# A routed mixture-of-experts kernel with a second set of open pages: 160 pages in 80 pairs in place of 144 in 72

**Trace summary.** One profiled execution on the slowest core, in us unless ns is written; L12 is line 12 of the kernel. 1 busy time (PEld: TensorE's weight loads), 2 busy tenths in 40 slices (PEclk: granted clock), 3 DMA queues, 4 the chain that ended last, 5 costly groups with the idle time before them and its releaser, 6 DMA issues.

```text
span 441.8 us, 10001 instructions
## 1 busy us (share of the span) xinstructions
PE 301.0 (68%) x3107; PEld 244.8 (55%) x3107; DVE 308.3 (70%) x977; ACT 251.5 (57%) x462; POOL 268.9 (61%) x278
## 2 busy tenths in 40 slices
PE   0256288785878989881079999889989998951110
PEld 0243166553567878771069978677777777730000
DVE  3988989878687587771024433698989898986445
ACT  0773088873676767571048877777777777631000
POOL 2003447777777777777810007777777777777773
PEclk9996679898999999997569999999999999976555
DMA  7999459964586888853266669999999999876553
GB/s 229 315 345 327 159 155 357 358 230 166 179 273 193 259 258 270 251 172 108 95 211 188 181 200 236 385 327 332 346 331 337 334 330 353 268 217 188 174 153 103
DMA packets 88675, 109.27 MB, mean 247 GB/s; under 512 B 9649, under 2 KB 78002, under 8 KB 88626
## 3 DMA queue, kind: packets, MB, share of 16 engines
q1 hardware_dynamic: 74656, 74.47, 52.6%
q0 software_dynamic: 12288, 33.57, 23.0%
q10 hardware_dynamic: 1682, 0.59, 0.5%
HBM read 55.91 MB, written 52.69 MB: 246 GB/s over the span
## 4 chain that ended last, share of the span: by engine, by line
PE 15%; DVE 13%; POOL 9%; issue 9%; DMA 4%; SPq 1%; ACT 1%; POOLq 0%; DVEq 0%; ACTq 0%
POOL xn_parts L639 7%; PE bank L851 6%; DVE xn_parts L1583 4%; PE bank L873 3%; PE bank L657 2%; DMA w_stage<-x_slots 2%; POOL x_slots L620 2%; DVE mix_sb L1560 2%; DMA xn_parts<-y_slots,slot_u 2%; DVE sh_silu L1546 2%; PE bank L864 1%; DVE mix_sb L1568 1%; DVE sh_h L1538 1%; DVE xn_f L1532 1%; PE bank L949 1%
## 5 line engine op out<-in xcount | busy, mean ns | idle before, releaser
L620 POOL DMA_INDIRECT x_slots<-xn_parts,slot_u x128 | 130.5, 1019 | 84.8 <-DVE slot_u L1254 36.1
L639 POOL DMA_INDIRECT xn_parts<-y_slots,slot_u x128 | 131.8, 1030 | 80.9 <-issue 74.2
L851 PE MATMUL bank<-w_all,xn_f 128*128 (+1 forms) x864 | 107.9, 275 | 3.8 <-issue 2.7
L851 PEld LDWEIGHTS bank<-w_all,xn_f 128*128 128x128 f16 x864 | 81.2, 98 | 17.6 <-issue 7.6
L1860 ACT ACTIVATE xn_f<-bank 128x1024 f16<-128x1024 f16 x72 | 73.3, 1018 | 24.8 <-PE bank L657 24.8
L1532 DVE SCALAR_TENSOR_TENSOR xn_f<-bank,xn_f 128x256 f32<-128x256 f32 x72 | 30.3, 422 | 81.4 <-ACT xn_f L1868 81.1
L1884 ACT ACTIVATE y_ring<-bank 128x512 f32<-128x512 f32 x72 | 43.0, 597 | 34.3 <-PE bank L873 31.5
L873 PE MATMUL bank<-w_all,sh_silu 128*128 (+1 forms) x432 | 61.4, 278 | 0.0
L657 PE MATMUL bank<-ident_h,w_stage 128*128 128x128 f16 x576 | 44.4, 220 | 25.0 <-DMA w_stage<-x_slots 24.0
L657 PEld LDWEIGHTS bank<-ident_h,w_stage 128*128 128x128 f16 x576 | 38.2, 98 | 27.4 <-DMA w_stage<-x_slots 24.7
L1583 DVE SCALAR_TENSOR_TENSOR xn_parts<-xn_parts,topk_w 128x256 f32<-128x256 f32 x90 | 38.6, 476 | 6.7 <-DMA xn_parts<-y_slots,slot_u 6.7
(11 more groups left out here) (215 smaller groups left out, 449.7 us busy)
## 6 DMA issues: line engine op xcount, KB each, us to landing
w_stage<-x_slots SPq DMA_DIRECT2D x72, 256.0 KB, 4.6
y_slots<-y_ring SPq DMA_DIRECT2D x72, 256.0 KB
x_slots<-zero_h SPq DMA_DIRECT2D x10, 1024.0 KB, 9.0
x_ring<-in_x SPq DMA_DIRECT2D x32, 256.0 KB, 5.3
w_stage<-in_w13t SPq DMA_DIRECT2D x17, 256.0 KB, 5.1
x_ring<-in_x SPq DMA_DIRECT2D x8, 512.0 KB, 7.5
out<-mix_sb SPq DMA_DIRECT2D x15, 256.0 KB, 4.6
w_stage<-in_w2t SPq DMA_DIRECT2D x17, 128.0 KB, 5.4
```

The source lines that it names most:

```text
L620: eng.indirect_dma_start(out=x_slots, out_offset=bass.IndirectOffsetOnAxis(ap=slot_u[:, n * TOPK + k:n * TOPK + k + 1], axis=0), in_=xn_pa ...
L639: eng.indirect_dma_start(out=fin_y[:, r, j, k, :], out_offset=None, in_=y_slots[0:2 * READY_PAIR[c] * P, :], in_offset=bass.IndirectOffset ...
L851: mm = eng.matmul(gu[:, j * 2 * F:(j + 1) * 2 * F], xg_T[:, n % 2, ((j * 2 + px) * KD + k) * P:((j * 2 + px) * KD + k + 1) * P], weights_o ...
```

**Starting point.**

| | before |
|---|---|
| time, median of 3 executions | 443.52 us (443.23 to 445.08) |
| the profiled execution: its own time / its span in the profile | 443.58 us / 441.8 us |
| PE, PEld (its weight loads) busy | 301.0 us (68%), 244.8 us (55%) |
| DVE (VectorE) busy | 308.3 us (70%) |
| ACT (ScalarE) busy | 251.5 us (57%) |
| POOL (GpSimd) busy | 268.9 us (61%) |
| POOL in the 128 scatters (L620) / the 128 gathers (L639) | 130.5 us / 131.8 us |
| DMA | 109.27 MB, 247 GB/s over the span |

**Computes.**

```python
x  = L0_attn_x                                   # (2, 2048, 256)
xn = _layernorm(x)
# s: state h_t = tanh(h A^T + u_t) of 16 values, out projection, sigmoid gate, residual
s  = _L0_attn_ref(xn, ...)
# g: 16 experts, top 4 of each token, 256 -> 2 x 128 -> 256, and one shared expert
scores = sigmoid(xt @ gate_w.T);  _, idx = top_k(scores + gate_b, 4)
w = scores[idx] / sum(scores[idx]) * 2.5
for e in range(16):
    y += comb[:, e, None] * ((silu(xt @ w1[e].T) * (xt @ w3[e].T)) @ w2[e].T)
y += shared_expert(xt)
g  = silu(y)
out = x + s * g
```

**Change tried.** Phase 1 no longer fills up the open pages of phase 0. Each of the first two phases has a set of 16 open pages of its own: pages 0 to 15 close with phase 0, and pages 64 to 79 take the rest of phase 1 and are filled up by phase 2. The pairs are now the 16 of phase 0's full pages, the 8 of its open pages, 8 full ones and 8 open ones of phase 1, and 40 of the last phase: 80. `PHASE_PAIR`, the pairs whose loads wait for a further phase's scatters, goes from [0, 16, 24] to [0, 24, 32]. The zero fill of pages has 12 pieces in place of 10. The slot arithmetic of phase 1 becomes that of phase 0 (`pages_full`, called for both, with `room_open` in place of `room_first` and `room_second`).

The last 67 scatters follow the half pairs at 1.25 to a half pair (1.65 before). The gathers begin at half pair 72 (74 before), at 1.05 to a half pair for 48 of them, and the other 80 from half pair 119 on at 1.4 (all at 1.3 before); gathers that fall behind the last half pair follow one another freely. The twelve units that VectorE sums beside the pairs stand at pairs 40 to 77.

```diff
-PAGES = MAIN_PAGES + EXPERTS
+PAGES = MAIN_PAGES + 2 * EXPERTS
...
-    OPEN_AT = KNOWN[1]
-    PAIRS = [*range(E, E + OPEN_AT, 2), *range(0, E, 2), *range(E + OPEN_AT, PAGES, 2)]
+    OPEN = [0, E + KNOWN[1]]
+    PAIRS = [*range(E, E + KNOWN[0], 2), *range(0, E, 2), *range(E + KNOWN[0], PAGES, 2)]
     NPAIR = len(PAIRS)
-    PHASE_PAIR = [0, KNOWN[0] // 2, KNOWN[1] // 2]
-    FILL_PIECES = [(first, first + 8) for first in range(E + KNOWN[1], PAGES, 8)]
-    FILLED_AHEAD = (0, 4, len(FILL_PIECES))
+    PHASE_PAIR = [0, (E + KNOWN[0]) // 2, (E + KNOWN[1]) // 2]
+    FILL_PIECES = [(first, first + 8) for first in range(OPEN[1], PAGES, 8)]
+    FILLED_AHEAD = (0, 6, len(FILL_PIECES))
...
-    READY_PAIR = [PHASE_PAIR[2] + EXPERTS // 2 if (c + 1) * 2 <= TILE0[1] else
-                  EXPERTS // 2 + CHOICES * max(TILE0[2], BT * -(-(c + 1) * 2 // BT)) // 2 for c in range(NT // 2)]
+    READY_PAIR = [PHASE_PAIR[2] if (c + 1) * 2 <= TILE0[1] else
+                  E + CHOICES * max(TILE0[2], BT * -(-(c + 1) * 2 // BT)) // 2 for c in range(NT // 2)]
...
-    PER_HEAD_STEP, PER_HALF_SCATTER, PER_HALF_GATHER = 1.4, 1.65, 1.3
+    PER_HEAD_STEP, PER_HALF_SCATTER, PER_HALF_GATHER = 1.4, 1.25, (1.05, 1.4)
...
-    SCATTER_HALF, GATHER_HALF = 5, 74
+    SCATTER_HALF, GATHER_HALF, EARLY_GATHERS = 5, (72, 119), 48
...
-        UNIT_PAIR = tuple(40 + 3 * c for c in range(12))
+        UNIT_PAIR = (40, 44, 47, 51, 55, 59, 63, 66, 69, 71, 74, 77)
...
             def beside_gather(i):
-                h = GATHER_HALF + int(i / PER_HALF_GATHER)
+                late = i >= EARLY_GATHERS
+                h = GATHER_HALF[late] + int((i - late * EARLY_GATHERS) / PER_HALF_GATHER[late])
                 if h <= 2 * NPAIR:
                     half_pair(h)
...
-            def pages_first():
...
-            def room_first():
...
-            def pages_second():
...
-            def room_second():
...
+            def pages_full(phase):
+                base, end = (0, PAGE0[SECOND_GROUP])[phase], page_end[:, phase, :]
+                f, rows, open_at = new_pages[phase], full_rows[phase], open_row[phase]
...
+            def room_open():
...
```

More of the change, by code:

```diff
@@ L69, in recurrent_gated_moe @@
     phase_of_group = {g: 0 if g < SECOND_GROUP else 1 if g == SECOND_GROUP else 2 for g in range(NGRP)}
-    PAGE0 = {g: 9 if g == SECOND_GROUP else 30 + 12 * (g - SECOND_GROUP - 1) for g in (SECOND_GROUP, *LAST_GROUPS)}
+    PAGE0 = {g: 7 if g == SECOND_GROUP else 16 + 12 * (g - SECOND_GROUP - 1) for g in (SECOND_GROUP, *LAST_GROUPS)}
     SLOT_STEPS = [9 if g == SECOND_GROUP else 6 for g in range(NGRP)]
     SLOT0 = [sum(SLOT_STEPS[:g]) for g in range(NGRP)]
-    READY_PAIR = [PHASE_PAIR[2] + EXPERTS // 2 if (c + 1) * 2 <= TILE0[1] else
-                  EXPERTS // 2 + CHOICES * max(TILE0[2], BT * -(-(c + 1) * 2 // BT)) // 2 for c in range(NT // 2)]
+    READY_PAIR = [PHASE_PAIR[2] if (c + 1) * 2 <= TILE0[1] else
+                  E + CHOICES * max(TILE0[2], BT * -(-(c + 1) * 2 // BT)) // 2 for c in range(NT // 2)]
     WG, W2 = KD * 2 * F, D
@@ L224, in recurrent_gated_moe @@
         idx_h = sb("idx_h", [P, GT, TOPK], f16)
-        iota_e, open_row = sb("iota_e", [P, E], f16), sb("open_row", [P, E])
+        iota_e = sb("iota_e", [P, E], f16)
+        open_row = [sb(f"open_row{i}", [P, E]) for i in range(2)]
         place = sb("place", [P, 2])
@@ L229, in recurrent_gated_moe @@
         chosen_any = sb("chosen_any", [P, NT, E], f16)
-        NREG = 3 + len(LAST_GROUPS)
-        count_i, pages_i = sb("count_i", [P, 2, E], i32), sb("pages_i", [P, 2, E], i32)
+        NREG = 2 + len(LAST_GROUPS)
+        count_i, pages_i = sb("count_i", [P, E], i32), sb("pages_i", [P, E], i32)
         page_end = sb("page_end", [P, NREG, E])
-        new_pages = [sb(f"new_pages{i}", [P, 2, E]) for i in range(2 + len(LAST_GROUPS))]
+        new_pages = [sb(f"new_pages{i}", [P, E]) for i in range(2 + len(LAST_GROUPS))]
         room = [sb(f"room{i}", [P, E]) for i in range(2 + len(LAST_GROUPS))]
         row_at = [sb(f"row_at{i}", [P, E]) for i in range(2 + len(LAST_GROUPS))]
-        full_rows, first_row, jump_0 = sb("full_rows", [P, E]), sb("first_row", [P, E]), sb("jump_0", [P, E])
+        full_rows, first_row, open_jump = ([sb(f"{k}{i}", [P, E]) for i in range(2)]
+                                           for k in ("full_rows", "first_row", "open_jump"))
         over, left = sb("over", [P, E]), sb("left", [P, E])
-        part, room_2 = sb("part", [P, E]), sb("room_2", [P, E])
-        start_1, jump_1, jump_2 = sb("start_1", [P, E]), sb("jump_1", [P, E]), sb("jump_2", [P, E])
-        moved, moved_2 = sb("moved", [P, E]), sb("moved_2", [P, E])
+        start_1, jump_1, moved = sb("start_1", [P, E]), sb("jump_1", [P, E]), sb("moved", [P, E])
         passed, passed_n = sb("passed", [P, NREG, E]), sb("passed_n", [P, 1])
@@ L557, in _ @@
                      allow_small_or_imprecise_dtypes=True).then_inc(iota_set, 1)
-            eng.iota(open_row[:, :], pattern=[[P, E]], base=0, channel_multiplier=0,
-                     allow_small_or_imprecise_dtypes=True).then_inc(iota_set, 1)
+            for i in range(2):
+                eng.iota(open_row[i][:, :], pattern=[[P, E]], base=OPEN[i] * P, channel_multiplier=0,
+                         allow_small_or_imprecise_dtypes=True).then_inc(iota_set, 1)
             eng.iota(place[:, :], pattern=[[KNOWN[1], 2]], base=E, channel_multiplier=1,
@@ L664, in x_transpose_part @@
                     eng.wait_ge(slots_made, SECOND_GROUP + 1)
-                    eng.wait_ge(page_step, PAGE0[SECOND_GROUP] + 17)
+                    eng.wait_ge(page_step, PAGE0[SECOND_GROUP] + 8)
                 if b:
@@ L752, in gates @@
                     eng.wait_ge(slots_made, len(FIRST_GROUPS))
-                    eng.wait_ge(page_step, 8)
+                    eng.wait_ge(page_step, 7)
                     eng.wait_ge(experts_step, 1)
@@ L812, in load_experts @@
             def load_experts(b0):
-                t = min(t for t in range(NPHASE) if b0 < E + KNOWN[t])
+                at_ = b0 - E if b0 < OPEN[1] else b0 - 2 * E
+                t = min(t for t in range(NPHASE) if at_ < KNOWN[t])
                 eng.wait_ge(experts_step, t + 1)
-                at_ = b0 - E
                 values = nc.values_load_multi_w_load_instructions(
@@ L822, in weights_of @@
             def weights_of(b, first, end):
-                if b < E:
-                    return w_all[:, b, first:end]
+                for opened in OPEN:
+                    if opened <= b < opened + E:
+                        return w_all[:, b - opened, first:end]
                 return w_all[:, bass.ds(expert_value[b], 1), first:end]
@@ L846, in pair_up @@
                     b = PAIRS[n] + j
-                    if b >= E and b % VL == 0:
+                    if b % VL == 0 and not any(opened <= b < opened + E for opened in OPEN):
                         load_experts(b)
@@ L1094, in choose @@
                 choose_marks(g)
-            def pages_first():
[L1098 to L1104, removed]
-                eng.wait_ge(zeroed, 6)
[L1106 to L1113, removed]
@@ L1115, in room_first @@
-            def room_first():
-                eng.wait_ge(page_step, 7)
-                eng.scalar_tensor_tensor(out=room[0][:, :], in0=full_rows[:, :], scalar=float(P), in1=count_cols(0),
+            def pages_full(phase):
+                base, end = (0, PAGE0[SECOND_GROUP])[phase], page_end[:, phase, :]
+                f, rows, open_at = new_pages[phase], full_rows[phase], open_row[phase]
+                eng.wait_ge(counted, phase + 1)
+                if phase:
+                    eng.wait_ge(page_step, base)
+                eng.tensor_scalar(count_i[:, :], count_cols(phase), 0.0, None, ALU.add).then_inc(page_step, 1)
+                eng.wait_ge(page_step, base + 1)
+                eng.tensor_scalar(pages_i[:, :], count_i[:, :], 7, None, ALU.arith_shift_right).then_inc(page_step, 1)
+                eng.wait_ge(page_step, base + 2)
+                eng.tensor_copy(f[:, :], pages_i[:, :]).then_inc(page_step, 1)
+                eng.wait_ge(zeroed, 6)
+                eng.wait_ge(page_step, base + 3)
+                eng.tensor_tensor_scan(end, f[:, :], zero_e[:, :], page_end[:, 0, E - 1:E] if phase else float(E),
+                                       ALU.add, ALU.add).then_inc(page_step, 1)
+                eng.tensor_scalar(rows[:, :], f[:, :], float(P), None, ALU.mult).then_inc(page_step, 1)
+                eng.wait_ge(page_step, base + 5)
+                eng.scalar_tensor_tensor(out=open_jump[phase][:, :], in0=end, scalar=-float(P), in1=open_at[:, :],
+                                         op0=ALU.mult, op1=ALU.add).then_inc(page_step, 1)
+                eng.scalar_tensor_tensor(out=first_row[phase][:, :], in0=end, scalar=float(P), in1=rows[:, :],
+                                         op0=ALU.mult, op1=ALU.subtract).then_inc(page_step, 1)
```

(66 more changed lines are left out.)

**Forecast.** Bounds: TensorE's 22.6 us wait for the last scatter and GpSimd's 128 gathers. Half pair 119 near 314 us, 106 us of gathers, 7.8 us of tail, with 1.8 us span-to-time against 2 us of clock: 428 us, 420 to 437.

**Effect.** The edit saved 2.1% of the run time.

The kernel after (below also just "after") takes 433.75 us (median of 9 executions, 431.68 to 436.21) against 443.38 us before (10 executions): the ratio is 0.9787, with a 95% interval of 0.9758 to 0.9817, so 9.6 us less. The interval lies clear of 1, and on both sides of 0.98.

The account below looks back on a forecast made before the run.

Parts of the forecast that it names:

- Eight pairs fit into the wait: TensorE ahead of the pair needing all scatters: eight added pairs cost 25 us, as much as the wait; pair 32 near 226 us.
- The gain is in the gathers: GpSimd's gathers: start near 238 us, four pairs after the one needing all scatters, where they started 13 pairs after it.
- The first gather near 238 us: Start of GpSimd's gathers: four pairs after pair 32 starts near 226 us, so near 238 us.
- Half pair 119: Second gather stretch: reached near 314 us (226 + 27.5 x 3.2), then 80 gathers at 1.33 us, 106 us, to 420 us.
- the clock term: TensorE's clock, no longer dropped by a long idle stretch, may return 2 us.
- The pairs with sums and gathers beside them at about 3.3 us: Pairs with sums beside them: 3.3 us instead of about 3.4, with gathers at 2.1 to a pair instead of 2.6.
- the 1.8 us between span and time: End of the kernel: 1.8 us added between the end of the span and the measured time.
- The two added fill pieces and the shorter slot arithmetic: Head of the kernel: 2.1 MB of added fill writes cost 0 to 2 us, shorter slot arithmetic returns as much.
- The way to end slower: Scatters held back by DMA queues or schedule: over 20 us wait stays, all shifts 25 us, about 453 us; slower 0.04.

**Why the prediction was right in its direction and 6 us short.**

The forecast was 428 us, 420 to 437; measured are 433.75 us, against 443.38 us before.

The main cause, outright: before, TensorE stood still for 22.6 us ahead of the pair whose pages need the last scatter. After, eight pairs that need only the earlier phases run in that time, the wait is 3.6 us, and the rest of the pairs ends about 3 us later than it did (the last pair's input copy starts at 384.1 us against 380.8 us, with 80 pairs in place of 72). Because the rows of tiles 0 to 11 lie in pages that are now through by pair 31, at the restart (the point at which TensorE goes on with the first pair that needs all scatters) and no longer eight pairs behind it, GpSimd's chain of 128 gathers, which sets the end, can start earlier. With such a wait put back (25.7 us, ahead of pair 24), the scatters at their old pace and everything else kept, the kernel took 454.9 us, 21 us above after; with the wait filled but the gathers and sums on the old schedule, moved on by the eight pairs, it took 435.6 us. So the filled wait brings most of the gain, 7.8 of 9.6 us by the medians, and the new schedule at most the other 1.9 us, which the intervals cannot tell from nothing.

Point by point:

- *Eight pairs fit into the wait, and pair 32, the first that needs all scatters, starts near 226 us.* Right: its input copy starts at 225.7 us. The last 67 scatters came about 1.3 us apart before and after, and the last one went out 1.0 us later than before although they were spread over more pairs.
- *The gain is in the gathers, which start some 27 us earlier.* Only in part: they started 20.6 us earlier, but with the first gather only 7.0 us earlier than before, on the old schedule moved on by eight pairs, the time was within 2 us of after. The rest of the earlier start ran into the next limit.
- *The first gather near 238 us, four pairs behind pair 32.* It went at 244.1 us. Half pair 72, at which the schedule lets it go, was reached at about 236 us, but a gather of tiles 0 to 11 also needs pair 31's result stored, and that store was issued at 239.3 us only. This 6 us cost nothing by itself, since another limit held the end.
- *Half pair 119, at which the schedule lets the other 80 gathers go, near 314 us, and from there these 80 back to back for 106 us.* This is the step that failed. Half pair 119 came at about 313.5 us and the 80 gathers took 105.6 us, both as said; but they began at 323.0 us, 9 us later. The forecast took the schedule for the only gate, and left out the one that the diff shows beside it: those gathers wait for all stores up to pair 55, issued at 318.9 us; the gather follows 4.0 us after that. The gathers asked of GpSimd in that stretch need pages that TensorE, ScalarE and SyncE have not finished. With that gate alone moved to pair 49 the kernel took 428.2 us. Of the 10 us by which the profiled execution stands above the forecast 9 us are this gate; most of the rest is the clock term below. That the forecast of half pair 119 itself came true is in part luck. It counted 27.5 pairs of 3.2 us from pair 32 on; the half pair is the end of the up matmuls of pair 57, and in the trace that is 25 pairs at 3.3 us from input copy to input copy and 4.9 us behind the last of them.
- *The pairs with sums and gathers beside them at about 3.3 us.* Between pairs 41 and 55 they took 3.5 us each. The forecast had read 3.4 us for before out of a stretch with 186 matmul records in 20 us; at its 30 records to a pair that is 3.2 us, the value that went into its sum, while the input copies of pairs 47 to 71 before stood 3.5 us apart. With the gathers and sums held back as on the old schedule, pairs 41 to 55 took 3.1 us each; with the gathers early but in one stretch, and the sums as in after, 3.5 us. So gathers and sums that start earlier make pair 55 come later, and pair 55 is what the second half of the gathers waits for; which of the two does it was not tried apart. Between these two runs the first gather moved by 17.2 us and pair 55's store, the other way, by 5.7 us. Most of the early start therefore ends in the wait for that store.
- *The clock, without the long idle stretch, may return 2 us.* Not seen in the profile of after: its granted clock was 0.83 over 220 to 240 us, against 0.81 before, and the twelve up matmuls behind the wait took 2.77 us in both. Only with the gate on pair 49 did the clock stay at 1.00 there. The term had cancelled the 1.8 us between span and time in the forecast.
- *The two added fill pieces and the shorter slot arithmetic, 0 to 2 us each way.* Nothing of them reaches the end: pair 0's input copy starts at 121.4 us against 123.1 us, and the last scatter goes out at 219.1 us against 218.1 us.
- *The way to end slower: a wait of over 20 us left ahead of pair 32, and about 453 us.* It did not happen. The run with such a wait ahead of pair 24 took 454.9 us, near that price but not by its terms: it is 21 us on 433.8 us, where the forecast had 25 us on 428 us.

In every kernel here but the one with the gate on pair 49, the end is the later of two sums: the first gather and about 176 us (128 gathers, the last landing and its sums), or the gather that the gate lets go (pair 55's store, before pair 47's) and about 113 us (80 gathers and the same tail). Before, the first held: 264.8 + 177.0 = 441.8 us. In after it would be 244.1 + 176 = 420 us, but the second gives 323.0 + 113.0 = 436.0 us. In the run with the old schedule the first holds again, 257.8 + 176.1 = 433.9 us, with pair 55's store, issued at 309.9 us, some 8 us ahead of need if it lands in 4.0 us as in after. The two schedules stand on opposite sides of the same limit, which is why they come out so near one another.

Of the 7.0 us by which the first gather comes earlier on the old schedule than before, 3.0 us are the wait for pair 31's store: before, the gather went 3.8 us after the half pair that opens the gathers, and on the old schedule with the wait filled 0.8 us after it. Another 0.8 us is the earlier restart of TensorE, and 3.2 us are the pairs: from the first input copy after the restart to that half pair it was 33.1 us in place of 36.3 us. The traces show where part of these 3.2 us lies. Before, six steps of the recurrence and the matmuls that close it still stand in the pairs behind the restart, and these pairs come 2.84 us apart; with eight more pairs ahead of it the recurrence is over before the restart, and most of the same pairs come 2.64 us apart, 1.3 us less over seven pairs. The last step of the recurrence, first before, then in after:

```profile
241.73 0.37 PE L899 MATMUL bank<-x_ring,rec_bd 128*128 128x32 f32 x2
```

```profile
214.25 0.37 PE L902 MATMUL bank<-x_ring,rec_bd 128*128 128x32 f32 x2
```

Another 0.9 us lies between the first two pairs behind the restart (3.6 us in place of 4.5 us). None of this was tried on its own.

SyncE's record of pair 55's store is 0.37 us long, and the gather behind it goes 4.0 us after its start. The Trainium skill's page "Perfetto Trace Analysis", section "Per-instruction lifecycle: what the profiler-reported window actually captures", says that the record of such a DMA covers the making of descriptors and not the movement of the data; this trace agrees. A chain that ends in a store must be summed with the landing.

**What to carry to other kernels.**

A wait that fills with other work pays only as far as the next limit behind it: before forecasting, list every gate of the engine that sets the end (here GpSimd's schedule, its buffers and the stores its gathers need) and give each its time, for the latest of them is the end. Work that is started earlier on one engine can slow the stage that produces the rest of its input, so that the start is gained and the end is not. When a static bound on readiness holds a chain, see how far it lies from what the data need; here six pairs of slack, which these inputs leave in the bound (the rows of tiles 12 to 19 lie in pages up to 98, in pair 49) and others may not, were worth 5.6 us.

**What the runs showed of the hardware.**

The short wait ahead of pair 32 costs more than its length in some of the profiles. In the profile of after TensorE stood for 3.6 us there, and its granted clock was 0.83 over the 20 us that hold the wait; with the gate of the gathers on pair 49 it stood for 2.8 us and the clock stayed at 1.00. The same stretch, first of after, then of that run:

```profile
220.00:240.00 20.00, 16.06 (x149) 13.53 (x147) 6.20 (x17) 11.39 (x21) 3.54 (x2) 0.83 0.61 189
```

```profile
220.00:240.00 20.00, 16.90 (x191) 15.33 (x192) 7.43 (x21) 14.07 (x27) 2.02 (x2) 1.00 0.75 230
```

The length of the wait alone does not tell the two cases apart. With the gathers on the old schedule and with them in one stretch the wait was shorter, 2.6 and 2.5 us, and the clock fell all the same, to 0.91 over these 20 us:

```profile
220.00:240.00 20.00, 17.35 (x181) 15.38 (x181) 6.93 (x20) 13.65 (x25) 1.80 (x1) 0.91 0.73 224
```

```profile
220.00:240.00 20.00, 17.84 (x181) 15.60 (x182) 6.51 (x18) 13.30 (x25) 1.09 (x1) 0.91 0.73 227
```

By the microsecond, the granted clock is 0.50 from 224 to 230 us in after, from 223 to 225 us and a little longer in both of these runs, and nowhere below 1.00 from 216 to 230 us in the run with the gate on pair 49. TensorE got through 149 matmul records of the 20 us in after and 191 in that run. In after the twelve up matmuls that follow the wait took 2.77 us, against 1.48 us for the same twelve at 312.0 us, and pair 33's input copy came 4.9 us behind pair 32's, against 2.7 us with the gate on pair 49. The Trainium skill's page "TensorE: Matmul & The Clock Gate", section "Part 1: The HAM clock gate", gives this clock two states, 1.2 and 2.4 GHz; the granted clock of 0.50 and 1.00 and the two durations, a factor of 1.87 apart, agree with that. By pair 33's input copy the profile of after stands 3.2 to 4.7 us behind the three profiles in which nothing ahead of that pair was changed, which is likely part of why it is 4 us above the median.
